# Differential attention layers on one core: where and how the finished head outputs are transposed and normalised

## The chip, the cores and the metric

One core of a Trainium2 chip runs the whole program in one launch. The metric is the device time of one execution in microseconds. Five queues work side by side: TensorE (PE), VectorE (DVE), ScalarE (ACT), GpSimd (POOL) and SyncE (SP, which only issues DMAs here); they meet at semaphores.

## The reference, cut to what matters

The reference is a tower of five stages. The change is in the fourth, four layers of differential attention with an MLP, on 16 sequences of 512 tokens and 128 features, 8 heads:

```python
qs = (xc @ wq.T).reshape(B, S, H, 2, F)           # H = 8, F = 8
ks_ = (xc @ wk.T).reshape(B, S, H, 2, F)
scores = jnp.einsum('bqhif,bkhif->ibhqk', qs, ks_) * F ** (-0.5)
atts = jax.nn.softmax(scores, axis=-1)
att = atts[0] - dw * atts[1]
vs = (xc @ wv.T).reshape(B, S, H, D // H)
o = jnp.einsum('bhqk,bkhe->bqhe', att, vs)
o = o / jnp.sqrt(jnp.mean(o * o, axis=(-2, -1), keepdims=True) + RMS_EPS) * rw
xa = (o.reshape(B, S, D) @ wo.T + bob) * (1.0 - dw)
xc = xa + xc
h = _layernorm(xc, g1, bn1)
h = jax.nn.gelu(h @ w1.T + bb1, approximate=False)
xc = h @ w2.T + bb2 + xc
```

## The kernel before, in words

Three functions run one after the other: `embed_attend_gate`, `blocks` (the four differential layers) and `quantised_layer`. Only `blocks` and the weight layout of `lay_out` change. `blocks` works through 64 items, one for each layer and sequence. An item has 16 groups, a head and one of its two attentions each; four groups make a quad. For each group there are four score tiles (queries on the partitions, for the row maxima) and four transposed-score tiles (keys on the partitions, for the exponentials), each 128x512.

The order on every engine is written out by hand in 64 slots n of an item (`item`, `between`). In slot n of item `it` TensorE issues the transposed-score tiles m from `issued(n - 1)` to `issued(n)` (one, and two in the slots of `EXTRA`; `score_t`, line 301), the score tile n of the item after (`score`, line 313), for every fourth m a `weigh_values` step (line 325: four f32 matmuls, each with 32 columns of values and 512 of probabilities, into four bands of 32 partitions of the one bank `o_ps`), and then what `between` has for the slot. The steps of a quad accumulate in `o_ps`; the first step of the next quad waits for `o_copied`. The steps that end quads 0 to 3 stand in slots 17, 31, 45 and 59, the first steps of the next quads in slots 20, 34, 48 and 6 of the next item.

- ScalarE: the exponentials (`exps`, 477); it copies each finished quad from `o_ps` to `oT_raw` (`copy_quad`, 482), and takes the other results out of the one shared bank `work_ps` (`copy_x`, `keep_projection`, `keep_values`, `scale_o`, `affine_h`, `hidden`), and the GELU of an item at the item's end.
- TensorE turns a copied quad with four 128x128 transposes (`turn_quad`, 334) into `work_ps`, so that tokens are on the partitions and each 32-column group holds 16 values and, in column 16, the sum of the exponentials.
- VectorE: the maximum of each score tile (`maximum`, 576; three `s_ps` banks, so the score of t waits until the maximum of t - 3 is taken), small transposes of the maxima (`turn_maxima`, 582), reciprocal and product of a turned quad (`normalise`, 588 and 593, into `o_norm`), the sums of squares, the residual additions, statistics and moments, and the addition of the MLP.
- GpSimd: the bf16 parts of the projections and maxima, `prepare`, `combine` (746, 753, 759: scale the second attention, add, square), `root_mean`, `norm_x`, `add_bias`.
- TensorE then turns the combined output back (`turn_o`, 363), ScalarE scales it by the RMS weights (`scale_o`, 505), TensorE multiplies by the output weights (`project_o`, 371), VectorE adds the residual (`add_attention`, 609; sets `x1_done`), GpSimd normalises, TensorE turns (`turn_h`) and runs `up` (385) and, in the next item, `down` (393).

So an item's attention is followed by its tail while the next item's attention runs, and the projections of the item two ahead run in the same slots. Every use of `work_ps` waits for the one before it, by the semaphore that `between` passes as `free`.

SP loads operands, splits' parts and weights in a fixed order (`item` of its block); GpSimd issues no DMA in `blocks`.

## Time and profile before

| | |
|---|---|
| three executions | 4659.43, 4674.28, 4677.55 us (median 4674.28) |
| the profiled execution, own time | 4672.32 us |
| its span, first to last instruction | 4670.5 us |
| mean granted TensorE clock over the span | 0.908 |
| busy: TensorE, VectorE, ScalarE, GpSimd | 4004.9, 3626.6, 3197.2, 1827.9 us |

In the profile an engine's busy time counts its instructions; a line number is that of the kernel before. In a timeline row instructions of one line that follow each other are merged, with the start of the first and the time from there to the end of the last; matmuls overlap, so for TensorE the distance from start to start is the price and not the length. f32 matmuls count twice. The text in brackets is the idle time of the engine before the row, and what ended it.

### The profile page before, as it was taken

The page shows a single profiled execution, that of the slowest core. Times are in us where ns is not written, and L with a number is a line of the kernel's source. Part 1 is how long each engine was busy: PE and PEld are TensorE (multiplying, and loading weights), DVE is VectorE, ACT ScalarE, POOL GpSimd, SP SyncE. Part 2 cuts the span into 40 slices and gives each one's busy share as a digit, 9 for nine tenths or more (in the row PEclk, how much of TensorE's full clock was granted, in tenths as well). Part 3 has the DMA queues.
Part 4 walks back from the last instruction along what each step waited for, and adds up shares of the span by engine and source line. Part 5 has one row for each costly group of instructions (what it writes and reads, how often), then busy time and mean ns, then how long its engine had stood idle before and what let it go on. Part 6 is the DMA issues. An engine that isn't in the chain of part 4 may idle for free. (4 is left out here: it accounts for less than half of the span.)

```text
span 4670.5 us, 79185 instructions
## 1 busy us (share of the span) xinstructions
PE 4004.9 (86%) x24162; PEld 1444.2 (31%) x24162; DVE 3626.6 (78%) x8224; ACT 3197.2 (68%) x5743; POOL 1827.9 (39%) x2585
## 2 busy tenths in 40 slices
PE   3545455599999999999999999999999999999954
PEld 2222222123333333333333333333333333333323
DVE  3666666588888888888888888888888888888729
ACT  1223222168888888888888888888888888888843
POOL 4333332223334444433434444334344444334338
PEclk7667666589999999999999999999999999999975
DMA  3112211222323222233222232323232223332112
GB/s 108 51 57 59 62 51 48 64 81 90 96 86 97 86 91 88 93 93 94 90 89 94 86 93 89 96 90 95 86 97 86 93 86 94 92 95 89 57 53 68
DMA packets 388026, 386.64 MB, mean 83 GB/s; under 512 B 104280, under 2 KB 341256, under 8 KB 385904
## 3 DMA queue, kind: packets, MB, share of 16 engines
q1 hardware_dynamic: 381472, 369.15, 25.4%
q0 software_dynamic: 6144, 12.60, 1.0%
q8 instruction: 187, 3.06, 0.3%
q14 instruction: 223, 1.83, 0.1%
HBM read 234.92 MB, written 146.53 MB: 82 GB/s over the span
## 5 line engine op out<-in xcount | busy, mean ns | idle before, releaser
L576 DVE TENSOR_REDUCE mx<-s_ps 128x1 f32<-128x512 f32 x4096 | 2614.3, 683 | 584.1 <-PE s_ps L313 573.8
L477 ACT ACTIVATE probs<-st_ps 128x512 f32<-128x512 f32 x4096 | 2243.0, 605 | 612.1 <-PE st_ps L301 601.2
L313 PE MATMUL s_ps<-k_ops,q_ops 48*128 48x512 bf16 x4096 | 1296.2, 387 | 18.2 <-DMA k_ops<-scr_k 3.0
L301 PE MATMUL st_ps<-q_ops,k_ops 51*128 51x512 bf16 x4096 | 1204.1, 383 | 21.8 <-ACT probs L477 20.6
L325 PE MATMUL o_ps<-probs,v_ops 128*32 128x512 f32 x8192 | 1093.5, 606 | 0.0
L301 PEld LDWEIGHTS st_ps<-q_ops,k_ops 51*128 51x128 bf16 x4096 | 273.0, 94 | 1153.5 <-ACT probs L477 993.8
L716 POOL CAST m_parts<-mxT 128x32 bf16<-128x32 f32 x128 | 26.8, 210 | 1034.4 <-DVE mxT L582 1034.4
L313 PEld LDWEIGHTS s_ps<-k_ops,q_ops 48*128 48x128 bf16 x4096 | 311.2, 93 | 373.5 <-DVE mx L576 308.0
L1147 ACT ACTIVATE t_probs<-t_st_ps 125x512 f32<-125x512 f32 x256 | 145.0, 595 | 282.2 <-PE t_st_ps L1067 281.0
L746 POOL TENSOR_SCALAR o_neg<-o_norm,ndw 128x512 f32<-128x512 f32 x64 | 99.7, 1558 | 576.7 <-DVE o_norm L593 576.7
L385 PE MATMUL work_ps<-hT,wt 128*128 128x512 f32 x512 | 290.0, 649 | 30.4 <-ACT hT L509 27.7
L393 PE MATMUL work_ps<-wt,u 128*128 128x128 f32 x2048 | 299.5, 291 | 4.7 <-ACT u L520 4.7
L393 PEld LDWEIGHTS work_ps<-wt,u 128*128 128x128 f32 x2048 | 251.7, 194 | 126.9 <-issue 119.7
L325 PEld LDWEIGHTS o_ps<-probs,v_ops 128*32 128x32 f32 x8192 | 161.2, 108 | 352.7 <-issue 251.0
L1058 PE MATMUL t_s_ps<-t_k_ops,t_q_ops 96*128 96x250 bf16 x512 | 126.1, 339 | 163.3 <-DVE t_mx L1252 134.6
L1252 DVE TENSOR_REDUCE t_mx<-t_s_ps 128x2 f32<-128x500 f32 x256 | 165.3, 676 | 97.1 <-PE t_s_ps L1058 87.3
L1378 POOL DMA_INDIRECT taps_in<-in_tap,idx x192 | 184.5, 961 | 67.4 <-issue 59.2
L785 POOL TENSOR_SCALAR xn<-x,mv,rstd 128x128 f32<-128x128 f32 x256 | 199.8, 792 | 15.6 <-POOL rstd L779 15.6
L515 ACT ACTIVATE u_in<-work_ps,wt 128x512 f32<-128x512 f32 x256 | 175.8, 687 | 8.7 <-PE work_ps L385 8.7
L334 PE MATMUL work_ps<-bl_ident,oT_raw 128*128 128x128 f32 x1024 | 162.8, 281 | 7.0 <-DVE x L631 0.9
L1067 PE MATMUL t_st_ps<-t_q_ops,t_k_ops 99*125 99x512 bf16 x256 | 133.3, 526 | 37.2 <-ACT t_probs L1147 25.4
L482 ACT COPY oT_raw<-o_ps 128x512 f32<-128x512 f32 x256 | 152.1, 594 | 10.5 <-PE o_ps L325 10.4
(194 smaller groups left out, 4446.9 us busy)
## 6 DMA issues: line engine op xcount, KB each, us to landing
scr_q<-parts SPq DMA_DIRECT2D x384, 128.0 KB, 1.9
scr_k<-parts SPq DMA_DIRECT2D x384, 128.0 KB, 1.9
q_ops<-scr_q SPq DMA_DIRECT2D x512, 96.0 KB, 2.2
k_ops<-scr_k SPq DMA_DIRECT2D x512, 96.0 KB, 2.3
wt<-in_w_tail SPq DMA_DIRECT2D x64, 708.0 KB, 4.5
xs<-x_hist SPq DMA_DIRECT2D x64, 256.0 KB, 2.8
xt<-x_hist SPq DMA_DIRECT2D x64, 256.0 KB, 2.7
x_hist<-x SPq DMA_DIRECT2D x64, 256.0 KB, 2.0
```

The source lines that it names most:

```text
L301: mm(st_ps[t % 3][:], k_ops[par][rows, g // 2, kt * P:(kt + 1) * P], q_ops[par][rows, g // 2, :], start=True, stop=True).then_inc(st_ready, 1)
L313: mm(s_ps[t % 3][:], q_ops[par][rows, g // 2, qt * P:(qt + 1) * P], k_ops[par][rows, g // 2, :], start=True, stop=True).then_inc(s_ready, 1)
L325: last = mm(o_ps[32 * j:32 * j + VW, :], v_ops[par][:, kt, (4 * q + j) // 2, :], probs[:, s % 4, j, :], start=kt == 0, stop=kt == 3)
L334: last = tr(work3[:, a, :], oT_raw[:, q % 2, a * P:(a + 1) * P], ident[:])
L385: mm(work_ps[:], w[:, W10 + j * P:W10 + (j + 1) * P], hT[:], start=True, stop=True).then_inc(w1_ready, 1)
L393: last = mm(work3[:, a, :], u[:, j, a * P:(a + 1) * P], w[:, W20 + j * P:W20 + (j + 1) * P], start=j == 0, stop=j == HT - 1)
L477: A(probs[:, s % 4, n % 4, :], st_ps[t % 3][:], ACT.Exp, scale=SCALE).then_inc(exp_done, 1)
L515: A(u_in[:, j, :], work_ps[:], ACT.Identity, bias=w[:, B10 + j:B10 + j + 1]).then_inc(u_in_done, 1)
L576: V.reduce_max(mx[:, f, c:c + 1], s_ps[t % 3][:], AX.X).then_inc(s_taken, 1)
L785: G.tensor_scalar(xn[:, a, :], x1[:, a, :], mv[:, a, 0:1], rstd[:, a:a + 1], ALU.subtract, ALU.mult).then_inc(xn_done, 1)
L1252: V.reduce_max(mx[:].rearrange("p (h a) -> p h a", a=QT)[:, 2 * n:2 * n + 2, tile], s_ps[t % 2][:, 0:2 * S_KEYS].rearrange("p (i t) -> p i ...
L1378: G.indirect_dma_start(taps_in[:, k, tile, :], None, taps[k], bass.IndirectOffsetOnAxis(ap=idx[:, c:c + 1], axis=0)).then_inc(gathered, 16)
```

## The change

- The quad is turned by VectorE: one 32x32-block transpose of `o_ps` (128x512) to `o_turn` in SBUF, in slots 18, 32, 46 and 60. It sets `o_copied`. ScalarE's `copy_quad` and TensorE's `turn_quad` are gone. In a block-turned tile the partition is 32 j + t (j the group of the quad, t the token in the block), and the 16 blocks hold tokens; column 16 of each block is the sum.
- VectorE inverts those sums one slot later (128x16); GpSimd multiplies (128x256, `combine`), for the second attention with the reciprocals scaled by -dw first, and adds the two halves into `o_pack`, after quad 1 and quad 3.
- VectorE turns `o_pack` back in blocks in slot 3 of the next item (`turn_back`), which gives the features on the partitions; TensorE's `turn_o` is gone. The rows are then in another order, so the rows of `Wo` and the RMS weights are laid out in it, and the groups' order in `w_qk` puts the four first attentions of four heads into one quad and the second ones into the next.
- The sum of squares of a token now lies over four partitions: VectorE sums 32 columns, TensorE adds over the partitions with a matrix `sel` of ones (`sum_parts`, four matmuls, slot 15), VectorE scales and adds epsilon (`mean_squares`, slot 16), GpSimd raises to -0.5.
- `project_o` moves from slot 28 to 18, `turn_x` from 18 to 22, the two `project` from 25 and 33 to 26 and 30, `turn_h` from 41 to 36; VectorE's additions from 29 and 30 to 20 and 21, statistics and moments from 31 and 32 to 22 and 23. GpSimd's `prepare` runs one item earlier.

```diff
@@ -36,6 +36,8 @@
+SQ = 32
+BLOCKS = TOK // SQ
...
+QUAD_TURNS = (18, 32, 46, 60)
...
-            def turn_quad(it, q, free, value):
-
-                pe.wait_ge(o_copied, it * 4 + q + 1)
+            def sum_parts(itt, free, value):
+
+                pe.wait_ge(sq_done, itt + 1)
+                pe.wait_ge(sel_ready, 1)
                 pe.wait_ge(free, count(value))
-                for a in range(QT):
-                    last = tr(work3[:, a, :], oT_raw[:, q % 2, a * P:(a + 1) * P], ident[:])
-                last.then_inc(oq_ready, 1)
+                for r in range(4):
+                    last = mm(work_ps[SQ * r:SQ * r + SQ, 0:QT], sel[:], partial[:].rearrange("p (a r) -> p r a", r=4)[:, r, :],
+                              start=True, stop=True)
+                last.then_inc(su_ready, 1)
...
-            def turn_o(itt, free, value):
-                pe.wait_ge(o_done, itt + 1)
-                pe.wait_ge(free, count(value))
-                for a in range(QT):
-                    last = tr(work3[:, a, :], o_tok[:, a, :], ident[:])
-                last.then_inc(ot_ready, 1)
...
                 if n in DOWN_SLOTS and tail_end:
-                    down(it - 2, wt[par], DOWN_SLOTS.index(n), v_done if maxima else oq_taken, it + 2 if maxima else 4 * it - 1)
+                    down(it - 2, wt[par], DOWN_SLOTS.index(n), v_done if maxima else u_in_done, it + 2 if maxima else HT * (it - 1))
                 if n == 15 and tail:
-                    turn_quad(it - 1, 3, x2_done if tail_end else v_done, it - 1 if tail_end else it + 2)
-                if n == 18 and projections:
-                    turn_x(it + 2, oq_taken if tail else v_done, 4 * it if tail else 2)
-                if n == 22 and tail:
-                    turn_o(it - 1, xt_done if projections else oq_taken, it + 3 if projections else 4 * it)
-                if n == 25 and projections:
-                    project(it + 2, 0, ot_done if tail else xt_done, it if tail else it + 3)
-                if n == 28 and tail:
-                    project_o(it - 1, w, q_out if projections else ot_done, it + 3 if projections else it)
-                if n == 33 and projections:
-                    project(it + 2, 1, x1_done if tail else q_out, it if tail else it + 3)
-                if n == 36:
-                    turn_quad(it, 0, k_out if projections else x1_done, it + 3 if projections else it)
-                if n == 39:
-                    turn_quad(it, 1, oq_taken, it * 4 + 1)
-                if n == 41 and tail:
-                    turn_h(it - 1, oq_taken, it * 4 + 2)
+                    sum_parts(it - 1, x2_done if tail_end else v_done, it - 1 if tail_end else it + 2)
+                if n == 18 and tail:
+                    project_o(it - 1, w, ms_done, it)
+                if n == 22 and projections:
+                    turn_x(it + 2, x1_done if tail else v_done, it if tail else 2)
+                if n == 26 and projections:
+                    project(it + 2, 0, xt_done, it + 3)
+                if n == 30 and projections:
+                    project(it + 2, 1, q_out, it + 3)
+                if n == 36 and tail:
+                    turn_h(it - 1, k_out if projections else x1_done, it + 3 if projections else it)
                 if n in UP_SLOTS and tail:
                     j = UP_SLOTS.index(n)
                     up(it - 1, w, j, u_in_done if j else ht_done, HT * (it - 1) + j if j else it)
-                if n == 57:
-                    turn_quad(it, 2, u_in_done if tail else oq_taken, HT * it if tail else it * 4 + 2)
                 if n == 59:
                     weigh_values(it, par, STEPS - 1)
                 if n == 61 and projections:
-                    values(it + 2, oq_taken, it * 4 + 3)
...
-            def copy_quad(it, q):
-                act.wait_ge(pv_done, it * STEPS + 4 * (q + 1))
-                act.wait_ge(oq_ready, count(it * 4 + q - 1))
-                nc.scalar.copy(oT_raw[:, q % 2, :], o_ps[:]).then_inc(o_copied, 1)
-
             def scale_o(itt, w):
                 act.wait_ge(ot_ready, itt + 1)
                 act.wait_ge(t_loaded, 32 * (itt + 1))
-                A(oT[:], work_ps[:], ACT.Copy, scale=w[:, RW0:RW0 + 1]).then_inc(ot_done, 1)
+                act.wait_ge(wo_ready, itt)
+                A(oT[:], o_back[:], ACT.Copy, scale=w[:, RW0:RW0 + 1]).then_inc(ot_done, 1)
...
-                    if m in (19, 35, 51):
-                        copy_quad(it, m // 16 - 1)
                     if m == 0 and maxima and tail:
                         keep_values(it + 1, 1 - par)
-                    if m == 1 and tail:
-                        copy_quad(it - 1, 3)
-                    if m == issued(18) - 1 and projections:
+                    if m == issued(8) - 1 and tail:
+                        scale_o(it - 1, w)
+                    if m == issued(23) - 1 and projections:
                         copy_x(it + 2)
-                    if m == issued(22) - 1 and tail:
-                        scale_o(it - 1, w)
-                    if m == issued(26) - 1 and projections:
+                    if m == issued(27) - 1 and projections:
                         keep_projection(it + 2, 0)
-                    if m == issued(34) - 1 and projections:
+                    if m == issued(31) - 1 and projections:
                         keep_projection(it + 2, 1)
-                    if m == issued(41) - 1 and tail:
+                    if m == issued(37) - 1 and tail:
                         affine_h(it - 1, w)
...
-            def normalise(it, q):
-
-                src = work_ps[:].rearrange("p (a j w) -> p a j w", a=QT, j=4)
-                dve.wait_ge(oq_ready, it * 4 + q + 1)
-                V.reciprocal(rz[:, q % 2, :, :], src[:, :, :, E]).then_inc(rz_done, 1)
-                dve.wait_ge(rz_done, it * 4 + q + 1)
-                if q == 0:
-                    dve.wait_ge(o_done, it)
-                dst = o_norm[:].rearrange("p (a q h) i e -> p a q (h i) e", a=QT, q=QUADS)[:, :, q]
-                V.tensor_tensor(dst, src[:, :, :, 0:E], rz[:, q % 2, :, :].unsqueeze(3).to_broadcast([P, QT, 4, E]),
-                                ALU.mult).then_inc(oq_taken, 1)
+            def turn_quad(it, q):
+
+                dve.wait_ge(pv_done, it * STEPS + 4 * (q + 1))
+                dve.wait_ge(mul_done, count(it * 4 + q - 1))
+                V.transpose(o_turn[:, q % 2].rearrange("p b w -> p (b w)"), o_ps[:]).then_inc(o_copied, 1)
+
+            def invert(it, q):
+                dve.wait_ge(o_copied, it * 4 + q + 1)
+                V.reciprocal(rz[:, q % 2, :], o_turn[:, q % 2, :, E]).then_inc(rz_done, 1)
+
+            def turn_back(itt):
+
+                dve.wait_ge(pk_done, 2 * itt + 2)
+                dve.wait_ge(ot_done, itt)
+                V.transpose(o_back[:], o_pack[:].rearrange("p b i e -> p (b i e)")).then_inc(ot_ready, 1)
 
             def sum_squares(itt):
                 dve.wait_ge(osq_done, itt + 1)
-                dve.wait_ge(ms_done, itt)
-                V.reduce_sum(sumsq[:], o_sq[:], AX.X).then_inc(sq_done, 1)
+                dve.wait_ge(su_ready, itt)
+                V.reduce_sum(partial[:], o_sq[:], AX.X).then_inc(sq_done, 1)
+
+            def mean_squares(itt):
+                dve.wait_ge(su_ready, itt + 1)
+                dve.wait_ge(pow_done, itt)
+                V.tensor_scalar(sumsq[:], work_ps[:, 0:QT], 1.0 / D, RMS_EPS, ALU.mult, ALU.add).then_inc(ms_done, 1)
...
-                    if n == 15 and tail:
-                        normalise(it - 1, 3)
-                    if n == 24 and tail:
+                    if n == 3 and tail:
+                        turn_back(it - 1)
+                    if n == 6 and tail:
                         sum_squares(it - 1)
-                    if n == 29 and tail:
+                    if n == 16 and tail:
+                        mean_squares(it - 1)
+                    if n in QUAD_TURNS:
+                        turn_quad(it, QUAD_TURNS.index(n))
+                    if n - 1 in QUAD_TURNS:
+                        invert(it, QUAD_TURNS.index(n - 1))
+                    if n == 20 and tail:
                         add_attention(it - 1, (0, 1))
-                    if n == 30 and tail:
+                    if n == 21 and tail:
                         add_attention(it - 1, (2, 3))
-                    if n == 31 and tail:
+                    if n == 22 and tail:
                         statistics(it - 1)
-                    if n == 32 and tail:
+                    if n == 23 and tail:
                         moments(it - 1)
                     if n == 33 and maxima:
                         turn_maxima(it + 1, 0)
-                    if n == 36:
-                        normalise(it, 0)
-                    if n == 39:
-                        normalise(it, 1)
-                    if n == 57:
-                        normalise(it, 2)
-
-
+
+            dve.wait_ge(ident_loaded, 16)
+            V.reduce_sum(sel[:], ident[:].rearrange("p (j t) -> p t j", j=4), AX.X).then_inc(sel_ready, 1)
...
-            def combine(itt):
-
-                pool.wait_ge(oq_taken, 4 * (itt + 1))
-                pool.nop(nofuse=True)
-                G.tensor_scalar(o_neg[:], o_norm[:, :, 1, :], ndw[:], None, ALU.mult).then_inc(neg_done, 1)
-                pool.wait_ge(neg_done, itt + 1)
-                pool.nop(nofuse=True)
-                pool.wait_ge(ot_ready, itt)
-                pool.nop(nofuse=True)
-                pool.wait_ge(osq_done, itt)
-                pool.nop(nofuse=True)
-                G.tensor_tensor(o_tok[:].rearrange("p a (h e) -> p (a h) e", h=HEADS), o_norm[:, :, 0, :], o_neg[:],
-                                ALU.add).then_inc(o_done, 1)
-                pool.wait_ge(o_done, itt + 1)
-                pool.nop(nofuse=True)
-                pool.wait_ge(sq_done, itt)
-                pool.nop(nofuse=True)
-                G.tensor_tensor(o_sq[:], o_tok[:], o_tok[:], ALU.mult).then_inc(osq_done, 1)
+            def combine(it, q):
+
+                pool.wait_ge(rz_done, it * 4 + q + 1)
+                pool.nop(nofuse=True)
+                if q % 2 == 1:
+                    G.tensor_scalar(rz[:, 1, :], rz[:, 1, :], ndw[:], None, ALU.mult).then_inc(neg_done, 1)
+                    pool.wait_ge(neg_done, 2 * it + q // 2 + 1)
+                    pool.nop(nofuse=True)
+                pool.wait_ge(pk_done, 2 * it + q // 2)
+                pool.nop(nofuse=True)
+                G.tensor_tensor(o_part[:, q % 2], o_turn[:, q % 2, :, 0:E], rz[:, q % 2, :].unsqueeze(2).to_broadcast([P, BLOCKS, E]),
+                                ALU.mult).then_inc(mul_done, 1)
+                if q % 2 == 1:
+                    pool.wait_ge(mul_done, it * 4 + q + 1)
+                    pool.nop(nofuse=True)
+                    pool.wait_ge(ot_ready, it)
+                    pool.nop(nofuse=True)
+                    pool.wait_ge(osq_done, it)
+                    pool.nop(nofuse=True)
+                    G.tensor_tensor(o_pack[:, :, q // 2, :], o_part[:, 0], o_part[:, 1], ALU.add).then_inc(pk_done, 1)
+
+            def square(it):
+                pool.wait_ge(pk_done, 2 * it + 2)
+                pool.nop(nofuse=True)
+                pool.wait_ge(sq_done, it)
+                pool.nop(nofuse=True)
+                packed = o_pack[:].rearrange("p b i e -> p b (i e)")
+                G.tensor_tensor(o_sq[:], packed, packed, ALU.mult).then_inc(osq_done, 1)
 
             def root_mean(itt):
 
-                pool.wait_ge(sq_done, itt + 1)
-                pool.nop(nofuse=True)
-                G.tensor_scalar(rms[:], sumsq[:], 1.0 / D, RMS_EPS, ALU.mult, ALU.add).then_inc(ms_done, 1)
                 pool.wait_ge(ms_done, itt + 1)
                 pool.nop(nofuse=True)
-                G.tensor_tensor(rms[:], rms[:], half[:], ALU.pow).then_inc(pow_done, 1)
+                pool.wait_ge(x1_done, itt)
+                pool.nop(nofuse=True)
+                G.tensor_tensor(rms[:], sumsq[:], half[:], ALU.pow).then_inc(pow_done, 1)
                 pool.wait_ge(pow_done, itt + 1)
                 pool.nop(nofuse=True)
                 G.tensor_scalar(rms[:], rms[:], omd[:], None, ALU.mult).then_inc(rms_done, 1)
@@ -798,19 +800,22 @@
                 w = wt[1 - par]
                 split_maxima(it, 1)
                 if tail:
-                    prepare(it - 1, w)
-                    combine(it - 1)
                     root_mean(it - 1)
+                combine(it, 0)
+                if tail:
+                    norm_x(it - 1)
+                prepare(it, wt[par])
                 if projections:
                     split_projection(it + 2, 0)
-                if tail:
-                    norm_x(it - 1)
-                if projections:
                     split_projection(it + 2, 1)
                 if maxima:
                     split_maxima(it + 1, 0)
+                combine(it, 1)
                 if tail:
                     add_bias(it - 1, w)
+                combine(it, 2)
+                combine(it, 3)
+                square(it)
 
...
-    turn1 = np.arange(D).reshape(GROUPS, F).T.reshape(-1)
+    order = [2 * (4 * (g // 8) + g % 4) + g // 4 % 2 for g in range(GROUPS)]
+    turn1 = np.arange(D).reshape(GROUPS, F)[order].T.reshape(-1)
+    rows1 = np.arange(D).reshape(2, 4, E).transpose(1, 0, 2).reshape(-1)
...
     a["w_tail"] = np.concatenate([
-        t(L["Wo"]), t(L["W1"]), t(L["W2"]).reshape(LAYERS, HT, P, D).transpose(0, 2, 1, 3).reshape(LAYERS, P, HID),
-        L["rms_w"].reshape(LAYERS, D, 1), L["g_ffn"][:, :, None], L["b_ffn"][:, :, None],
+        t(L["Wo"])[:, rows1], t(L["W1"]), t(L["W2"]).reshape(LAYERS, HT, P, D).transpose(0, 2, 1, 3).reshape(LAYERS, P, HID),
```

## Rows read from the trace of the kernel before

**Rows 1.** The page: TensorE's busy time, and its granted clock in 40 slices.

```profile
PE 4004.9 (86%) x24162; PEld 1444.2 (31%) x24162; DVE 3626.6 (78%) x8224; ACT 3197.2 (68%) x5743; POOL 1827.9 (39%) x2585
...
PEclk7667666589999999999999999999999999999975
```

**Rows 2.** Timeline of GpSimd: start us, us, engine, line, operation, tiles, count [idle before].

```profile
2000.84 1.27 POOL L740 TENSOR_TENSOR xb<-xt,bos 128x512 f32<-128x512 f32 x1 [0.21 <-POOL bos L735]
...
2055.96 1.26 POOL L740 TENSOR_TENSOR xb<-xt,bos 128x512 f32<-128x512 f32 x1 [0.21 <-POOL bos L735]
```

**Rows 3.** Stretches: us, busy time of each engine (x instructions), clock, DMA.

```profile
2000.84:2055.96 55.12, 54.01 (x348) 18.67 (x344) 45.89 (x89) 45.57 (x82) 22.08 (x34) 1.00 0.29 90
...
2045.90:2056.10 10.20, 9.64 (x59) 3.97 (x58) 9.93 (x18) 9.95 (x14) 2.08 (x8) 1.00 0.44 122
```

**Rows 4.** Timeline of TensorE, slots around quad 3's turn.

```profile
2008.61 0.38 PE L301 MATMUL st_ps<-q_ops,k_ops 51*128 51x512 bf16 x1
2008.96 0.63 PE L334 MATMUL work_ps<-bl_ident,oT_raw 128*128 128x128 f32 x4
...
2009.52 0.60 PE L313 MATMUL s_ps<-k_ops,q_ops 48*128 48x512 bf16 x2
2009.75 0.38 PE L301 MATMUL st_ps<-q_ops,k_ops 51*128 51x512 bf16 x1
2010.05 1.07 PE L325 MATMUL o_ps<-probs,v_ops 128*32 128x512 f32 x8
2011.05 0.39 PE L301 MATMUL st_ps<-q_ops,k_ops 51*128 51x512 bf16 x1
```

**Rows 5.** Timeline of TensorE: `project_o`, the second `project`, the first `up`.

```profile
2019.88 1.13 PE L371 MATMUL work_ps<-wt,oT 128*128 128x128 f32 x8
...
2023.78 1.13 PE L357 MATMUL work_ps<-xT,wqk 128*128 128x512 f32 x2
...
2033.49 1.10 PE L385 MATMUL work_ps<-hT,wt 128*128 128x512 f32 x2 [0.42 <-ACT hT L509]
```

**Rows 6.** Timeline of VectorE: additions, and the stretch without idle time.

```profile
2022.01 0.60 DVE L609 SCALAR_TENSOR_TENSOR x<-work_ps,rms,xb 128x128 f32<-128x128 f32 x2
2022.53 0.68 DVE L576 TENSOR_REDUCE mx<-s_ps 128x1 f32<-128x512 f32 x1
...
2045.94 1.29 DVE L576 TENSOR_REDUCE mx<-s_ps 128x1 f32<-128x512 f32 x2 [0.24 <-PE s_ps L313]
...
2047.77 5.05 DVE L576 TENSOR_REDUCE mx<-s_ps 128x1 f32<-128x512 f32 x8
...
2057.63 2.54 DVE L576 TENSOR_REDUCE mx<-s_ps 128x1 f32<-128x512 f32 x4 [1.59 <-PE s_ps L313]
```

**Rows 7.** Groups by line: count | busy us, mean ns | idle before, its releasers.

```profile
L576 DVE TENSOR_REDUCE mx<-s_ps 128x1 f32<-128x512 f32 x4096 | 2614.3, 683 | 584.1 <-PE s_ps L313 573.8
L477 ACT ACTIVATE probs<-st_ps 128x512 f32<-128x512 f32 x4096 | 2243.0, 605 | 612.1 <-PE st_ps L301 601.2
...
L593 DVE TENSOR_TENSOR o_norm<-work_ps,rz 128x256 f32<-128x256 f32 x256 | 108.7, 425 | 8.8
...
L746 POOL TENSOR_SCALAR o_neg<-o_norm,ndw 128x512 f32<-128x512 f32 x64 | 99.7, 1558 | 576.7 <-DVE o_norm L593 576.7
...
L753 POOL TENSOR_TENSOR o_tok<-o_norm,o_neg 128x512 f32<-128x512 f32 x64 | 82.1, 1283 | 17.3 <-POOL o_neg L746 17.3
...
L588 DVE RECIPROCAL rz<-work_ps 128x16 f32<-128x16 f32 x256 | 63.5, 248 | 21.9 <-PE work_ps L334 21.9
...
L582 DVE STREAM_TRANSPOSE mxT<-mx 128x32 f32<-128x32 f32 x128 | 25.8, 201 | 0.0
```

**Rows 8.** Timeline of TensorE: slot 56, the first `down`, slot 7 after it.

```profile
2045.51 0.39 PE L313 MATMUL s_ps<-k_ops,q_ops 48*128 48x512 bf16 x2
...
2052.59 1.16 PE L393 MATMUL work_ps<-wt,u 128*128 128x128 f32 x8
...
2057.17 0.60 PE L313 MATMUL s_ps<-k_ops,q_ops 48*128 48x512 bf16 x2
```

39 lines of the change are left out of this document (20 added, 19 removed).

## The prediction

> **What bounds the kernel now.** I read the page first: TensorE is busy 86% of the span, and from about a quarter of the span on the row of its clock shows 9, the top digit, slice after slice: the 2.4 GHz level [rows 1]. Busy is not the same as bound, so I took one item. The same GpSimd addition (line 740) recurs after 55.12 us [rows 2]; in such a stretch TensorE is busy for 54.0, VectorE for 45.9, ScalarE for 45.6 and GpSimd for 22.1 us [rows 3]. The reader should see that TensorE has about 1 us spare and the others 9 or more. Then the order of TensorE's groups gives prices from start to start [rows 4]: a slot with one score matmul and one transposed-score matmul, which run side by side, takes 0.22 us (2009.52 to 2009.75); the last such slot ahead of an f32 group 0.35 or 0.31; four 128x128 transposes 0.56; a step of four `weigh_values` matmuls 1.00 (2010.05 to 2011.05). TensorE follows this price list nearly everywhere. Where it doesn't, it waits: before `up` 0.42 for `hT`, and at line 357 for `x1` [rows 5]. From `project_o` (2019.88) to that matmul are 3.90 us, and the list gives 1.06 (the group's 1.13 less the 0.07 by which a `weigh_values` group's 1.07 outlasts its step) + 0.22 + 0.22 + 0.31 for slots 29 to 31, 1.00 for a weigh step, 0.22 + 0.31 for slots 32 and 33: 3.34, so 0.55 is that wait.
>
> One stretch is bound otherwise. From 2045.9 to 2056.1 VectorE is busy for 9.93 of 10.2 us [rows 3]: fifteen maxima, a normalisation and a small transpose follow one another with no idle time, and the next maximum then waits 1.59 us for TensorE [rows 6]. So the last slots of an item and the first of the next belong to VectorE, because there TensorE has little but scores. (ScalarE is as full there, 9.95 us, with the GELU and what it has delayed, but it loses one copy in it.) What TensorE saves there isn't saved, and what VectorE gets there is paid.
>
> **What goes from TensorE.** Each item has four `turn_quad` groups and one `turn_o` group of four transposes. One costs 0.35 + 0.56 - 0.22 = 0.69 us [rows 4]. Those for quads 3, 0, 1 and `turn_o` (slots 15, 36, 39, 22) stand in stretches that TensorE bounds: 4 x 0.69 = 2.76 us. The one for quad 2 (slot 57) is in VectorE's stretch and is counted with it.
>
> **What comes to TensorE.** `sum_parts`: four f32 matmuls with 32 weight columns and 4 moving columns. No such row exists. Above it is bounded by the transposes' 0.69, below by the change of type alone, 0.35 - 0.22 = 0.1 [rows 4]. I take 0.30: the streaming is nearly nothing, but weights must still be loaded. The other groups only change slots; their order is free of cost as far as operands are ready, which the walks below test.
>
> **The new VectorE transposes.** Per item four of 128x512 from PSUM and one from SBUF. The only row is 128x32 at 201 ns; a 128x512 reduction takes 683 ns [rows 7]. Below, a transpose isn't faster than such a reduction, as both stream 512 f32. Above, sixteen times the small one would be 3.2 us. The small one can't be all streaming, since a reciprocal of only 16 elements takes 248 ns [rows 7]; between that reciprocal and the reduction the price grows by 435 ns for 496 elements, 0.88 ns each, but a normalisation of 256 elements takes 425 ns, 1.01 ns for each beyond the first 32 at 0.20 us; with the dearer one I get 0.20 + 480 x 1.01 = 0.69 us, and 0.62 from start to start, as the eight maxima in 5.05 us do (4.37 / 7) [rows 6]. The Trainium skill, "Vector Engine (DVE) Microarchitecture Reference", section on the reshape front-end, says that the transposing array sustains one element per cycle and lane. By that the estimate stays; by a half rate it would be 1.2 us and the sum below would be zero. Its page "VectorE: DVE Perf Modes", on the three transpose paths, speaks against the change: it sends 128x128 transposes to TensorE and gives 311 ns for a VectorE one; four times that, 1.24 us, would likewise leave no gain.
>
> VectorE loses four normalisations (0.25 + 0.43 us each, some 0.63 from the start of one to the next maximum) and gains four times 0.62 + 0.17 for the reciprocal, 0.62 for turning back and about 0.1 for `mean_squares`: plus 1.4 us on 45.9. That is no bound by itself against 53, but its place matters.
>
> **Walk 1, slots 18 to 22** (0 is the start of score 18). TensorE: `project_o` 0.31 to 1.37, slot 19 at 1.37, slot 20 (two transposed tiles) at 1.59, `weigh_values` 2.12 to 3.12, slots 21 and 22, and `turn_x` would start at 3.65. It now needs `x1_done`. A maximum starts 0.46 after its score (2057.17 to 2057.63) [rows 6, 8]. VectorE: maximum 18 from 0.46, quad 0 turned from 1.08 to 1.77 (in time for `weigh_values` at 2.12, so no wait), maximum 19 at 1.83, reciprocal 2.45, maximum 20 at 2.62, first additions 3.24 (0.52, as 2022.01 to the next maximum), maximum 21 at 3.76, second additions 4.38 to 5.0. So `turn_x` waits 1.4. The same walk for the old order gives 0.65 where 0.55 was measured, so I take 1.3.
>
> **Walk 2, slots 32 to 34.** `o_ps` is one bank, and it is now freed by VectorE, one maximum later, not by ScalarE's copy. Maximum 32 runs from 0.46 to 1.08, the transpose to 1.78; `weigh_values` of slot 34 could start at 0.97. Wait 0.85. Quad 2 (slots 46 to 48) has an `up` of 1.06 between and quad 3 (slots 60 to 6) many slots, so they cost nothing; without that cover each would cost the same 0.85.
>
> **Walk 3, slot 56 to slot 7 of the next item.** It took 2045.51 to 2057.17 = 11.66 us [rows 8]. New: VectorE from 0.46 does fifteen maxima at 0.62 with a small transpose 0.13, the quad's transpose 0.62 and its reciprocal 0.17 (for the normalisation's 0.63), and the new turn back behind maximum 3 hides behind `down` (1.16 long). TensorE gets score 3 at 6.9, score 6 at 8.9, then `weigh_values` and `down`: slot 7 at 11.3. Gain 0.35.
>
> **GpSimd and queues.** The chain for quad 3 is one small scaling, a multiply and an addition of 256 elements (half of line 753's 1283 ns [rows 7]), with hops 2.1 us; VectorE reaches the turn back six maxima, 3.9 us, later. If the strided multiply cost double, it is still in time. GpSimd trades a 1558 ns scaling and a 1283 ns addition for six halves, about +1 us on 22. Its `prepare` and splits stand ahead of `combine(it, 1)`, which nobody needs before slot 60. SP's list is unchanged; its stores of parts start some 2 us later and have 10 us to spare. ScalarE loses four copies, but bounds nothing.
>
> **Sum per item:** -2.76 (turns), -0.35 (walk 3), +0.30 (`sum_parts`), -0.55 and -0.42 (old waits: `x1` at slot 33 and `hT`, which now has seven slots from turn to use), +1.3 and +0.85 (new waits) = -1.63 us. Over 62 items with full neighbours -101 us. The profiled execution took 4672.3, the median 4674.3 is 2 above it: 4573.
>
> **Rivals.**
> - *The new waits don't form* (VectorE is further ahead than in the walks; walk 1 errs by 1). Then 3.3 us per item are left: about 4468. For it: VectorE idles over 9 us per item. Against: the walk found the old `x1` wait within 0.1. Chance 0.15.
> - *Transposes near 1.2 us.* Every 0.1 us on one adds 0.1 in walk 1, 2 and 3, so 0.3 per item or 19 us. At 1.2 us the gain is gone: about 4660. A sum with some other unseen wait of 1 to 1.5 us ends there as well. Chance 0.22.
> - *Slower:* the transposes in VectorE's stretch and before `x1` cost 1.7 us or more; from 1.25 on the change loses. At 1.7 it is +1.4 us per item: 4760. Only the upper bound speaks for it. Chance 0.07.
> - *It doesn't bind:* TensorE's freed time turns into waiting for ScalarE's exponentials. Those take 605 ns each [rows 7], 64 of them 38.7 us of 53, and they lose the copies, so this would need a bound that isn't seen: about 4670. Chance 0.06.
> - The forecast, 4530 to 4615: 0.50.
>
> About 0.5% is what a measurement can tell from no change. Below 4651 lie the forecast, the first rival and some of the second: 0.78; within 0.5% 0.14; above 0.08. The range, 4500 to 4662, leaves out the last part of the first rival and the slow ones.
>
> **What would show it.** The transpose of `o_ps` at 0.70 us; item period 53.5; TensorE waiting over 1 us for `x1` at `turn_x` and 0.85 for the quad at line 325's slot 34; `hT` wait gone; `sum_parts` under 0.4. The forecast is wrong if the transpose is over 0.9, if TensorE's waits for VectorE exceed 3.5 us per item, or if GpSimd is late for the turn back.

## The result, and the profile after

The changed kernel takes 4632.77 us (median of four runs, 4631.99 to 4636.95) against 4671.85 us for the kernel before in the same comparison: a ratio of 0.9922, with a 95% interval of 0.99 to 0.9943. The forecast was 4573. So the sign was right and the size was not: 0.8% instead of 2.2%. The profiled execution has a span of 4630.2 us, 40.3 less than before. The page after, to be held against [rows 1]:

```profile
PE 3827.9 (83%) x23394; PEld 1306.6 (28%) x23394; DVE 3711.8 (80%) x8353; ACT 3070.8 (66%) x5487; POOL 1920.5 (41%) x2905
...
PEclk7667666589999999999999999999999999999975
```

TensorE lost 177 us of busy time (4004.9 to 3827.9), and the span lost 40. VectorE gained 85. The work did leave TensorE; most of the time did not. The groups by line say that a transpose costs what was forecast, 0.69 us (line 570 turns a quad, 574 inverts, 580 turns back):

```profile
L570 DVE STREAM_TRANSPOSE o_turn<-o_ps 128x512 f32<-128x512 f32 x256 | 180.8, 706 | 26.9 <-PE o_ps L330 26.9
L574 DVE RECIPROCAL rz<-o_turn 128x16 f32<-128x16 f32 x256 | 60.4, 236 | 0.1
L580 DVE STREAM_TRANSPOSE o_back<-o_pack 128x512 f32<-128x512 f32 x64 | 44.9, 702 | 1.0 <-POOL o_pack L754 1.0
```

TensorE's waits in `blocks`, in all, how often, and the longest:

```profile
...
PE work_ps L356 <- DVE x L600: 77.1, 61, 1.3
PE s_ps L318 <- DVE mx L558: 60.7, 124, 0.6
...
PE st_ps L306 <- ACT probs L468: 37.5, 141, 1.5
PE o_ps L330 <- DVE o_turn L570: 29.4, 65, 0.5
```

The first is the new wait of `turn_x` for `x1`, 1.26 us in each of 61 items, where 1.3 was forecast. The second and third are for VectorE's maxima and ScalarE's exponentials; in the kernel before they were 1.0 and 20.6 us.

An item now takes 54.63 us instead of 55.12. Three stretches of it, as in [rows 3]: the whole, the stretch from VectorE's first additions of `x1` to its next idle time, and slots 2 to 5 with the first `down`:

```profile
2602.60:2657.24 54.64, 51.38 (x333) 16.54 (x332) 47.22 (x91) 43.59 (x77) 23.53 (x39) 1.00 0.30 94
2604.39:2610.10 5.71, 4.45 (x31) 1.29 (x27) 5.71 (x19) 4.18 (x9) 1.63 (x3) 1.00 0.02 4
2641.48:2644.58 3.10, 2.85 (x18) 1.39 (x18) 3.10 (x7) 2.43 (x6) 2.35 (x6) 1.00 0.78 216
```

In the second and third VectorE is busy all the time. TensorE's timeline over the first half of an item (compare [rows 5]):

```profile
2601.52 1.16 PE L371 MATMUL work_ps<-wt,oT 128*128 128x128 f32 x8
...
2606.24 0.63 PE L356 MATMUL work_ps<-bl_ident,xs 128*128 128x128 f32 x4 [1.26 <-DVE x L600]
...
2615.75 0.39 PE L306 MATMUL st_ps<-q_ops,k_ops 51*128 51x512 bf16 x1 [0.25 <-ACT probs L468]
...
2616.60 1.06 PE L330 MATMUL o_ps<-probs,v_ops 128*32 128x512 f32 x8 [0.45 <-DVE o_turn L570]
...
2620.49 0.85 PE L306 MATMUL st_ps<-q_ops,k_ops 51*128 51x512 bf16 x2
2620.96 0.39 PE L318 MATMUL s_ps<-k_ops,q_ops 48*128 48x512 bf16 x1
2621.44 0.39 PE L306 MATMUL st_ps<-q_ops,k_ops 51*128 51x512 bf16 x1
```

The reader sees the two forecast waits, and a third that has no bracket: from 2620.49 to 2621.44 two transposed-score tiles take 0.95 us, where such tiles follow each other after 0.22 when nothing holds them. To find such waits I took every run of score tiles between two f32 groups, subtracted 0.22 us for each pair and 0.09 for the change of type, and called the rest waiting. By that, one item before is 51.79 us of work and 3.33 of waits, one item after 48.87 and 5.76 (the forecast's walk 3 stands in the first row with -0.69 and in the sixth with +0.34):

| per item, us | forecast | measured |
|---|---|---|
| five groups of four transposes gone | -3.45 | -3.10 |
| `sum_parts` (0.18) and the wait behind it (0.24) | +0.30 | +0.42 |
| wait for `x1` (0.55 to 1.34) | +0.75 | +0.79 |
| wait for `hT` (0.50 gone) | -0.42 | -0.50 |
| slots 31 to 34, `o_ps` | +0.85 | +0.94 |
| waits in slots 56 to 3 (1.42 to 2.04) | +0.34 | +0.62 |
| waits in slots 34 to 41 (0.22 to 0.52) | 0 | +0.30 |
| other | 0 | +0.04 |
| sum | -1.63 | -0.49 |

Sixty items at -0.49 are -29 us; the first item's GELU is 7.4 us earlier, the last three items together are 9.2 us shorter, and three items were longer, by 5 us in all, because TensorE's clock fell in them: -40, the difference of the spans.

### The profile page after: what moved, and what is told of

Its sections match the earlier page's. It is cut to its first block and busy times, and to the rows that moved or that the text cites. A ratio compares the mean times of both kernels' runs of the same rounds, so it can differ in the third digit from the quotient of the medians.

```text
span 4630.2 us, 78418 instructions
## 1 busy us (share of the span) xinstructions
PE 3827.9 (83%) x23394; PEld 1306.6 (28%) x23394; DVE 3711.8 (80%) x8353; ACT 3070.8 (66%) x5487; POOL 1920.5 (41%) x2905
## 5 line engine op out<-in xcount | busy, mean ns | idle before, releaser
L468 ACT ACTIVATE probs<-st_ps 128x512 f32<-128x512 f32 x4096 | 2209.4, 602 | 748.8 <-PE st_ps L306 745.1
L318 PE MATMUL s_ps<-k_ops,q_ops 48*128 48x512 bf16 x4096 | 1320.6, 388 | 65.0 <-DVE mx L558 60.7
L306 PE MATMUL st_ps<-q_ops,k_ops 51*128 51x512 bf16 x4096 | 1240.0, 385 | 50.9 <-ACT probs L468 37.5
L318 PEld LDWEIGHTS s_ps<-k_ops,q_ops 48*128 48x128 bf16 x4096 | 294.4, 94 | 377.9 <-DVE mx L558 287.3
L770 POOL TENSOR_TENSOR rms<-sumsq,half 128x4 f32<-128x4 f32 x64 | 66.4, 1037 | 688.4 <-DVE sumsq L590 688.4
L740 POOL TENSOR_SCALAR rz<-rz,ndw 128x16 f32<-128x16 f32 x128 | 41.5, 324 | 716.5 <-DVE rz L574 716.3
L745 POOL TENSOR_TENSOR o_part<-o_turn,rz 128x256 f32<-128x256 f32 x256 | 158.8, 620 | 145.3 <-DVE rz L574 112.4
L570 DVE STREAM_TRANSPOSE o_turn<-o_ps 128x512 f32<-128x512 f32 x256 | 180.8, 706 | 26.9 <-PE o_ps L330 26.9
L1387 POOL TENSOR_SCALAR t_rstd<-t_mv 128x4 f32<-128x4 f32 x48 | 10.9, 227 | 373.5 <-DVE t_mv L1240 373.5
```

Of the source, the lines that this page charges most:

```text
L306: mm(st_ps[t % 3][:], k_ops[par][rows, g // 2, kt * P:(kt + 1) * P], q_ops[par][rows, g // 2, :], start=True, stop=True).then_inc(st_ready, 1)
L318: mm(s_ps[t % 3][:], q_ops[par][rows, g // 2, qt * P:(qt + 1) * P], k_ops[par][rows, g // 2, :], start=True, stop=True).then_inc(s_ready, 1)
L468: A(probs[:, s % 4, n % 4, :], st_ps[t % 3][:], ACT.Exp, scale=SCALE).then_inc(exp_done, 1)
L570: V.transpose(o_turn[:, q % 2].rearrange("p b w -> p (b w)"), o_ps[:]).then_inc(o_copied, 1)
```

## Experiments

Each was compared with the kernel before on the same chip. "An item" is the distance from one GELU to the next where the clock stayed at its upper level; within a run nearly all of these agree to 0.02 us. A time with a ratio and an interval is the median of four or more executions, a time without them is one execution. A fall of the clock is counted between 1100 and 4380 us of the span; in the kernel before there is none, in the changed one there are three.

**1. `turn_x` where `x1` is ready.**

```diff
-                if n == 22 and projections:
+                if n == 24 and projections:
                     turn_x(it + 2, x1_done if tail else v_done, it if tail else 2)
```

(with the two `project` one slot later each, and ScalarE's copies after them)

> The changed kernel with turn_x in slot 24 for 22, the two projections in 27 and 31 for 26 and 30, and ScalarE's copies of them behind. In the trace of the changed kernel TensorE waits 1.34 us per item at turn_x for x1_done. If each wait is a loss of its own (local theory), nearly all of it comes back: the item goes from 54.63 to about 53.4 us, the run to about 4555. If TensorE's freed time is taken by the pace of ScalarE or VectorE in any case (pace theory), the item stays above 54.2.

Measured: 4655.26 us, ratio 0.9961 [0.9947, 0.9975]: some 18 us slower than the change, by the two ratios. An item took 54.88. The wait of 1.34 for `x1` was gone, and three runs with four transposed-score tiles each, with no f32 group inside, now waited 0.60, 0.78 and 0.55 us. That is the pace theory's side: here a wait that was taken away came back where the groups no longer stood between the tiles.

**2. Three of four transposes left out of the kernel before.**

```diff
-                for a in range(QT):
+                for a in range(1):
```

(in `turn_quad` and `turn_o`)

> The kernel before with only the first of the four 128x128 transposes in each turn_quad and turn_o; the rest of the turned tile is left out, so its output isn't the reference's. Three matmuls of 0.11 us are gone five times per item, 1.65 us. If TensorE's list prices are right and its time is worth its length (local theory), the item goes from 55.12 to about 53.8 us, as the quad 2 turn saves nothing. If the saved time goes elsewhere (pace theory), it stays above 54.5.

Measured: 4652.56 us, an item 54.58: 0.54 of the 1.65 us taken out came back. Quad 0's turn in the kernel before, its length and what follows:

```profile
2247.44 0.63 PE L334 MATMUL work_ps<-bl_ident,oT_raw 128*128 128x128 f32 x4
...
2248.68 1.07 PE L325 MATMUL o_ps<-probs,v_ops 128*32 128x512 f32 x8
```

and in this kernel:

```profile
2245.24 0.30 PE L334 MATMUL work_ps<-bl_ident,oT_raw 128*128 128x128 f32 x1
...
2245.57 0.39 PE L313 MATMUL s_ps<-k_ops,q_ops 48*128 48x512 bf16 x1
2245.80 0.38 PE L301 MATMUL st_ps<-q_ops,k_ops 51*128 51x512 bf16 x1
2246.17 0.39 PE L313 MATMUL s_ps<-k_ops,q_ops 48*128 48x512 bf16 x1
2246.48 1.07 PE L325 MATMUL o_ps<-probs,v_ops 128*32 128x512 f32 x8
```

Both are 1.24 us from the turn to the weigh step: all of the 0.33 was lost. Quad 1 kept 0.25, quad 3 and `turn_o` some 0.15 each, quad 2 nothing. This is the heart of the case; experiments 3, 6 and 7 ask who took it.

**3. Exponentials of half the columns in the changed kernel.**

```diff
-                A(probs[:, s % 4, n % 4, :], st_ps[t % 3][:], ACT.Exp, scale=SCALE).then_inc(exp_done, 1)
+                A(probs[:, s % 4, n % 4, 0:TOK // 2], st_ps[t % 3][:, 0:TOK // 2], ACT.Exp, scale=SCALE).then_inc(exp_done, 1)
```

> The changed kernel with the exponential of each transposed tile only over its first 256 of 512 columns; the other half is left out (a constant stands there). ScalarE's piece goes from 0.60 to about 0.39 us. The trace of the changed kernel has TensorE waiting for ScalarE about 0.41 us at slot 6, 0.41 at slot 34 and 0.4 in slots 40 and 41. If those are its own losses, the item falls by 0.8 to 1.2 us (the one at slot 34 is partly replaced by the wait for o_copied). If ScalarE isn't a bound, it stays within 0.2 of 54.63.

Measured: 4638.94 us; an item 53.95, but every second one 55.30. An exponential took 384 ns. Slots 38 to 41 waited 0.20 instead of 0.52, so 0.32 there was ScalarE's; the 0.94 of slots 31 to 34 stayed. An item without a fall is 0.68 shorter, under the 0.8 to 1.2 expected: 0.32 of it there, 0.22 in slots 3 to 6. The whole run gained nothing on the changed kernel, as TensorE's clock now fell in 29 places (experiment 5).

**4. The quad's transpose ahead of the slot's maximum on VectorE.**

```diff
+                    if n in QUAD_TURNS:
+                        turn_quad(it, QUAD_TURNS.index(n))
...
-                    if n in QUAD_TURNS:
-                        turn_quad(it, QUAD_TURNS.index(n))
```

> The changed kernel with VectorE's transpose of a quad ahead of the maximum of its slot, not behind it. o_copied comes 0.6 us earlier. Local theory: the 0.53 us wait for o_copied at slot 34 is gone and the 0.41 us for ScalarE stays, so about 0.5 us per item. If the maximum that is now late (0.6 us) holds up the scores instead, no gain or a loss up to 0.6.

Measured: 4634.31 us; slots 31 to 34 waited 0.42 instead of 0.94, as expected, and an item took 54.01, 0.62 less, but nearly every second one 55.20.

**5. Work put into TensorE's gaps.** Four added transposes, whose results nobody uses, in slot 40 of the changed kernel; in slot 57 of experiment 4's; and into `o_ps` in slots 0 and 2 of experiment 4's.

```diff
+                if n in (0, 2) and tail:
+                    pe.wait_ge(o_copied, it * 4)
+                    for a in range(QT):
+                        tr(o_ps[:, a * P:(a + 1) * P], ident[:], ident[:])
```

> The changed kernel with one more group of four 128x128 transposes on TensorE in slot 40, into the free work bank, read by nobody: 0.56 to 0.59 us of added work per item. In the changed kernel slots 38 to 41 hold four transposed tiles with no f32 group between, and TensorE is held up there by 0.52 us. If such a run waits for ScalarE to free the first of three banks (pace theory), the added group only fills the wait and the item stays within 0.2 us of 54.63. If TensorE's time is worth its length (local theory), it becomes 55.2.

> The kernel of e4 (quad turned ahead of the maximum) with a group of four transposes added in slot 57, where TensorE waits for VectorE. In e4 an item took 54.01 us, but nearly every second one 55.20, with the granted clock at its lower level for a moment behind the stretch in which TensorE waits (slots 56 to 3). If that waiting is what the clock answers to (clock theory), the filler takes the long items away: all near 54.0 to 54.2 and the run near 4595. If the clock doesn't depend on it, every second item stays at 55.2 and the run at 4634 or above.

> The kernel of e4 with two groups of four transposes added in slots 0 and 2, into the quad bank, free there, read by nobody; this is the stretch in which TensorE issues ten pairs of score matmuls in 3.1 us (slots 62 to 3), waiting for VectorE 1.65 us of it, and right behind which the clock fell in every second item of e4. The filler of e6 in slot 57 stood ahead of that stretch and changed nothing. If this waiting is what the clock answers to (clock theory), the long items (55.20) vanish, all items are near 54.0 and the run near 4590. If the clock answers to the sum of TensorE's work instead, there are as many long items as in e4 or more.

Measured: slot 40: 4670.06 us, an item 55.06, +0.43 for 0.68 of added work, so 0.25 of it fell into the wait: half of the 0.52 waited there was still waited, and the item came out nearer the local theory's 55.2 than the pace theory's 54.8 at most. Slot 57: 4625.26, 0.9906 [0.9888, 0.9924], an item 54.01, and still 26 of 60 at 55.20: a miss. Slots 0 and 2: 4614.04, 0.9887 [0.987, 0.9903], every item at 54.32, no long ones; the time is 24 us above the forecast 4590, as the added work itself costs 0.31 an item. In experiment 4, TensorE's timeline at a long item, with the granted clock just before and after 2262.3 in the first two of the stretches under it; the third is the same place of the item before, where the clock didn't fall, and the fourth, of the kernel with transposes in slots 0 and 2, again the same place:

```profile
2261.80 0.39 PE L318 MATMUL s_ps<-k_ops,q_ops 48*128 48x512 bf16 x1
2262.12 1.97 PE L393 MATMUL work_ps<-wt,u 128*128 128x128 f32 x8
2264.02 0.60 PE L306 MATMUL st_ps<-q_ops,k_ops 51*128 51x512 bf16 x1
```

```profile
2259.10:2262.30 3.20, 3.09 (x12) 0.82 (x12) 3.20 (x8) 3.17 (x6) 1.65 (x3) 1.00 0.69 205
2262.33:2265.74 3.41, 3.41 (x15) 1.84 (x14) 2.97 (x7) 1.81 (x5) 1.89 (x5) 0.51 0.38 121
2205.10:2208.30 3.20, 3.09 (x12) 0.82 (x12) 3.20 (x8) 3.17 (x6) 1.66 (x3) 1.00 0.58 171
```

```profile
2249.40:2252.60 3.20, 2.97 (x18) 1.41 (x17) 3.20 (x7) 3.17 (x6) 1.46 (x3) 1.00 0.60 189
```

The clock fell to the 1.2 GHz level right behind slots 62 to 3 (26 of 27 falls stand behind score 3), where TensorE had issued twelve matmuls in 3.2 us and waited between them (their records overlap the waits, so the row shows 3.09 us busy); the `down` behind it took 1.97 us instead of 1.16. With the added transposes in that stretch it never fell. The Trainium skill, "TensorE: Matmul & The Clock Gate", part 1, says that the throttled state is the default and activity releases it; these two runs agree, with 27 falls without the added work and none with it.

The waiting alone doesn't decide it, though. The third row is as thin as the first, without a fall, and the changed kernel waits 1.75 us in these slots, more than the 1.65 of experiment 4, and its clock fell three times in 60 items. What makes the difference between 3 and 27 no run here shows. In experiment 9 the same added work didn't help.

**6. Exponentials, then maxima, of half the columns in the kernel before, each with and without three of four transposes.** This tells directly which engine's pace took what experiment 2 didn't give back. The edit for the maxima (that for the exponentials is as in 3):

```diff
-                V.reduce_max(mx[:, f, c:c + 1], s_ps[t % 3][:], AX.X).then_inc(s_taken, 1)
+                V.reduce_max(mx[:, f, c:c + 1], s_ps[t % 3][:, 0:TOK // 2], AX.X).then_inc(s_taken, 1)
```

> The kernel before, with exponentials of only the first 256 of the 512 columns (the other columns hold ones and enter the sums so). ScalarE's exponential falls from 0.60 to about 0.35 us. Theory: the waits of TensorE behind runs of four transposed tiles go (0.42 in slots 3 to 6, 0.15 to 0.2 in slots 36 to 38, some of slots 60 and 61), so an item takes 54.3 to 54.6 us instead of 55.12. Rival (TensorE alone is the bound in the kernel before): 55.0 to 55.1.

> The kernel of e14, with three of the four transposes of every turn_quad and turn_o left out, as in e2. Theory (ScalarE's pace took what e2 didn't give back): against e14 an undisturbed item is shorter by 1.3 to 1.65 us, where the same removal with whole exponentials gave 0.54. Rival (VectorE's maxima, or something else on TensorE, took it): shorter by 0.4 to 0.7 again.

> The kernel before, with row maxima over only the first 256 of the 512 columns. VectorE's maximum falls from 0.62 to about 0.37 us, 64 of them per item. An item: 53.9 to 54.6 us instead of 55.12, if VectorE's waits of TensorE go (x1 in slots 31 to 33 most of 0.55, part of 1.26 in slots 62 to 3) and those for ScalarE stay (hT 0.50, 0.42 in slots 3 to 6).

> The kernel of e16 with three of the four transposes of every turn_quad and turn_o left out, as in e2. New theory (VectorE's pace of maxima took what e2 didn't give back): an item is shorter than e16's by 1.2 to 1.65 us. Rival (TensorE's stretches are held by both engines alike, so ScalarE's exponentials of 0.60 us take it as soon as VectorE doesn't): shorter by 0.4 to 0.9.

| | all transposes | one of four | an item, difference |
|---|---|---|---|
| whole | 55.12 | 54.58 (e2) | 0.54 |
| half exponentials | 54.79 (e14) | 54.25 (e15) | 0.54 |
| half maxima | 54.12 (e16) | 53.01 (e17) | 1.11 |

e14 gained 0.33 of the 0.5 to 0.8 expected; slots 3 to 6 still wait 0.20 of 0.42. e16 came out as expected. (Times: 4650.19, 4623.23, 4620.76 and 4547.72 us for e14 to e17, with 2, 7, 32 and 17 falls of the clock in them, which is why the items and not the times are compared.) My theory until then, ScalarE's pace, fell: with exponentials of 386 ns not one hundredth more came back. With maxima of 418 instead of 683 ns twice as much did. e17 at quad 0's turn:

```profile
2242.18 0.30 PE L334 MATMUL work_ps<-bl_ident,oT_raw 128*128 128x128 f32 x1
...
2242.97 1.07 PE L325 MATMUL o_ps<-probs,v_ops 128*32 128x512 f32 x8
```

0.79 us, where e16 has 1.09: 0.30 of 0.33 kept, and the same at quad 1, quad 3 and `turn_o` (0.27 each). Only quad 2's (slot 57) is still lost, 0.19 of it in slots 58 and 59 and 0.14 in slots 62 to 3. So it came out a little under the 1.2 expected: four places of five answered. VectorE was to be seen in the trace of the kernel before, had I looked at more than one stretch. Three stretches of one item:

```profile
2211.29:2221.38 10.09, 9.56 (x57) 3.90 (x57) 9.92 (x18) 9.84 (x14) 2.00 (x8) 1.00 0.42 127
2227.99:2234.20 6.21, 6.21 (x49) 1.77 (x44) 6.15 (x11) 5.28 (x11) 2.53 (x2) 1.00 0.60 197
2241.87:2253.14 11.27, 11.14 (x74) 3.37 (x72) 11.20 (x30) 8.99 (x18) 8.20 (x11) 1.00 0.21 70
```

In all three, 27.6 of 55.12 us, VectorE (the third busy time) has no idle time worth the name. The turns of quads 2, 3, 0 and 1 stand in them; `turn_o` (2234.72) starts 0.1 us after the next such run of VectorE's work, which lasts 3.7 us. TensorE looks just as busy, but a matmul's record covers more than its turn.

**7. The change with half maxima.** The same edit on the changed kernel.

> The changed kernel with row maxima over only the first 256 of the 512 columns. New theory: with VectorE out of the way the change gives most of what the sum of TensorE's work says, so an item is shorter than e16's by 1.3 to 2.3 us (in whole kernels 0.49). Rival (ScalarE takes it): shorter by 0.3 to 0.8.

Measured: 4589.05 us, an item 53.39 against 54.12 for e16: 0.73 shorter, where the whole kernels differ by 0.49. The number is the rival's, not mine. The waits that stayed: 1.01 of 1.34 for `x1`, 0.67 of 0.94 in slots 31 to 34, 0.53 in 38 to 41, 1.52 of 1.75 in 62 to 3. So with quick maxima the change pays only 0.24 more, since most of its own new waits have other causes. Of these, 0.32 in slots 38 to 41 is ScalarE's (experiment 3) and 0.52 in slots 31 to 34 the place of the quad's transpose (experiment 4); how `x1`'s wait divides between the additions, the transpose and the order of groups wasn't tested. The clock fell in 45 places.

**8. Quad 3's transpose out of the full stretch.** In place of slot 60, quad 3 is turned in slot 3 of the next item, inverted in slot 4, turned back in slot 9 and its sum of squares taken in slot 12, and ScalarE's `scale_o` and GpSimd's work for the quad come after these; the rest is experiment 4's kernel.

```diff
-QUAD_TURNS = (18, 32, 46, 60)
+QUAD_TURNS = (18, 32, 46)
...
+                    if n == 3 and tail:
+                        turn_quad(it - 1, 3)
+                    if n == 4 and tail:
+                        invert(it - 1, 3)
-                    if n == 3 and tail:
+                    if n == 9 and tail:
                         turn_back(it - 1)
```

> The kernel of e4 with quad 3's transpose in slot 3 of the next item and its reciprocal in slot 4, so that VectorE has 0.8 us less between slots 56 and 3 (turn_back in slot 9, sums of squares in 12). VectorE theory: TensorE's waits there (0.51 and 1.65) shrink by 0.6 to 0.8 in sum, the undisturbed item goes from 54.01 to about 53.3, and as the waiting stretch is shorter the clock falls less often than in e4: run near 4560. If ScalarE behind its GELU holds the same slots, under 0.2 us is gained.

Measured: **4575.15 us, 0.9806 [0.9789, 0.9822]**, better than both kernels. An item 53.62, 1.01 less than the change's; the waits in slots 62 to 3 are 0.49 less than the change's, those in 31 to 34 0.52 less (that is experiment 4's part), and the clock fell three times. Against experiment 4 an item is 0.39 shorter where some 0.7 was expected: the wait of 0.52 in slots 56 to 59 stayed. Of the 59 us between the two runs 23 are that, most of the rest the falls that didn't come. A second version also divides `turn_h` between slots 33 and 36:

> The kernel of e11 with turn_h in two halves, token blocks 0 and 1 in slot 33 and 2 and 3 in slot 36. If every run of four transposed-score tiles with nothing but matmuls of scores between waits for ScalarE (theory), the half in slot 33 hides some 0.3 to 0.4 us of the wait in slots 31 to 34 and costs about 0.1 more in all: an item at 53.3 to 53.4 us against 53.62, the time about 4557 us. If that wait belongs to the quad's transpose on VectorE (rival), the half hides nothing and adds: 53.7, about 4580. If GpSimd's normalisation isn't ready for slot 33, TensorE waits there and it is worse than 4590.

Measured: 4576.67 us, 0.9798 [0.9778, 0.9818], an item 53.52. The wait of 0.42 in slots 31 to 34 went, but two half groups take 0.15 more than one, the run of tiles cut in two 0.10 more, and 0.08 of waiting appeared in slots 36 to 38: 0.09 is left, where 0.22 to 0.32 was expected. The two can't be told apart by the time.

**9. The groups in another order**, on experiment 4's kernel: `turn_x` to 26, `sum_parts` to 18, `project_o` to 22, `down` and `up` to (3, 9, 12, 15) and (40, 43, 47, 50), and the work of the others with them; then the same with added transposes in slot 57, in slots 0 and 2, and with quad 3 late.

```diff
-DOWN_SLOTS = (3, 6, 9, 12)
-UP_SLOTS = (43, 47, 50, 53)
+DOWN_SLOTS = (3, 9, 12, 15)
+UP_SLOTS = (40, 43, 47, 50)
```

> The kernel of e4 with the f32 groups spread so that all but one of the gaps between two weigh steps holds one: down in slots 3, 9, 12, 15, sum_parts 18, project_o 22, turn_x 26, projections 29 and 33, turn_h 37, up 40, 43, 47, 50, VectorE's additions in 23 and 24. Pace theory: the waits of 0.94 (slots 31 to 34) and 0.52 (38 to 41) go, one of about 0.5 comes in slots 52 to 55, and the wait for x1_done shrinks from 1.34 to about 0.5. An undisturbed item takes 52.5 to 53.2 us. Local theory gives the same for the x1 and o_copied waits, but nothing for the spreading: 53.3 or more.

> e7 with the filler of e6 in slot 57. If both the pace theory and the clock theory hold, items near 53 us without long ones between, and the run near 4540. If the clock doesn't answer to the filler, long items remain, as in e4.

> The kernel of e7 with the same two groups in slots 0 and 2. In e7 the slots 60 to 3 took TensorE 3.76 us for ten pairs and the clock fell in most items, mean item near 55.8. Clock theory: undisturbed items near 53.4 and few long ones, run near 4560. If the clock answers to the sum of work, no change or worse than 4709.

> e7 with quad 3 turned late, as in e11. Undisturbed item 52.7 to 53; the stretch of slots 60 to 3 goes from 3.76 us to about 3.1. Clock theory: fewer falls than in e7, run well under 4709; if it is as short as in the kernel before (2.68), none.

Measured: 4709.69, 4706.52 (1.0079 [1.0062, 1.0096]), 4777.09 and 4693.65 us: all misses. The first had items of 53.37, but the mean is 55.88. TensorE's weight loads now wait for a transfer:

```profile
PEld st_ps L306 <- DMA q_ops<-scr_m: 145.6, 62, 3.8
```

These are the rows of the maxima; they arrive late because GpSimd reaches the splits of the maxima late, behind work that moved: in the median item it begins them 46 us after the item's GELU, in experiment 4 41. TensorE then stands still for some 2 us before slot 0, and its clock fell 55 times (290 us at the lower level). With the added transposes in slots 0 and 2 the wait for this transfer is as long (143.8 us in all), the clock fell 52 times, 29 of them ahead of the first added group, and the run was the slowest of all: here the added work came behind the idle time, and it didn't keep the clock up. With quad 3 late it fell 53 times, hardly fewer. A list that is better for TensorE alone was worse for the queue that feeds it.

## Why the prediction was right in direction and wrong in size

**What failed first is the sentence that four turns "stand in stretches that TensorE bounds".** I took one item's busy times, found 54.0 against 45.9 us, and took one stretch as the exception. There were three. Experiment 2 prices the step: of 1.65 us taken from TensorE 0.54 came back, and experiment 6 shows that VectorE's maxima took half of the rest (0.57 of 1.11). These two measure the kernel before. In the changed kernel itself, by the table, the four turns were to give 2.76 us and gave 1.94: 2.48 by their own price, less 0.30 of new waiting in slots 34 to 41 and 0.24 behind `sum_parts`, where quad 3's turn had been. Nor is it VectorE's maxima alone that hold them there: half maxima make the change worth only 0.24 more (0.73 instead of 0.49, experiment 7). So TensorE didn't bound the places of quads 3 and 0 above all, and which engine did differs from place to place.

**The turns** were 0.62 us each and not 0.69: the groups take 0.56 to 0.59 themselves, and a change of type 0.09, where the forecast's 0.35 - 0.22 = 0.13 had 0.04 of a wait in it; and with five groups gone and `sum_parts` added only three changes of type went. That is 0.35 of the 1.14 us missed.

**Walk 3 (slots 56 to 7)** was to give 0.35 and gave 0.02: 11.66 to 11.64 us. It priced VectorE's new order at its bare pace. Experiment 8, which moves the 0.70 us transpose, its reciprocal and the turning back out of slots 60 to 3, shortens slots 62 to 3 from 3.08 us in experiment 4 to 2.68, so they were on the path there. The walk also missed that four transposed-score tiles follow one another in slots 3 to 6 and wait 0.42 (0.20 with half exponentials, so at least 0.22 for ScalarE), before the change as after it; its new time lacks that wait and the measured old one has it.

**Slots 34 to 41** were costed at nothing. The groups that stood between the tiles are gone, and 0.30 of new waiting stands there; experiment 3 gives 0.32 of the 0.52 waited there to ScalarE, experiment 7 (half maxima) leaves the 0.52 as it was. That is the mechanism of the rival "It doesn't bind", given 0.06, in one place. As a whole that rival, with its 4670 us, is refuted: with half exponentials no more of the turns' time comes back (e15), and with whole ones and half maxima twice as much does (e17).

**`sum_parts`** was 0.18 itself, under the 0.30 taken, but 0.24 appears behind it; 0.15 of that stays with half maxima (experiment 7). That so short a group hides nothing is the likely reason, and not shown.

**What held:** the transpose at 0.706 us (0.69), so the rival of 1.2 us fell. (The Trainium skill, "VectorE: DVE Perf Modes", on the three transpose paths, gives 311 ns for 128x128 in bf16; four times that, an estimate from the page's figure, is 1.24 us, and the measurement decides for 0.706.) The Trainium skill's rule of one element per cycle and lane ("Vector Engine (DVE) Microarchitecture Reference", reshape front-end) the trace agrees with: 706 ns against 679 for a maximum of as many elements. Walk 1's wait for `x1` (1.3; 1.26 in the rows, 1.34 with its surroundings) and walk 2's for `o_ps` (0.85; 0.94) held, and so did the end of the `hT` wait. In walk 2's place the rows name the quad for 0.45 only and ScalarE for 0.25 ahead of it: two waits lie over each other there. With half exponentials the 0.94 stayed (experiment 3), with the transpose earlier 0.42 was left (experiment 4), so the walk had the longer of the two right and didn't see the other. GpSimd was in time: the turn back waited for it 1.0 us in all 64 items together. "The new waits don't form" and "slower" fell with these. Of the signs that it named for itself being wrong, one is in doubt: TensorE's waits for VectorE were to stay under 3.5 us per item. The rows name VectorE for 2.7; the three places where it takes part, by the table, add up to 4.3 (1.34, 0.94 and 2.04).

**Left open:** what the forecast's fifth turn (slot 57) loses its time to. With half exponentials and with half maxima it still returns nothing. That fits two engines that are both full there (9.92 and 9.84 of 10.09 us, first row of the three stretches in experiment 6), but both at once were not tried.
